# One gate-input buffer instead of two, and an eleventh slot in the ring of adjacency loads, in a two-layer gated graph network

## Chip, cores and metric

The kernel runs on one core of one Trainium2 chip. The metric is the device time of one execution in microseconds.

## The reference

x has 8192 rows of 64 features, adj is a dense float32 matrix of 8192 x 8192 (256 MB). Two layers of a gated graph network are computed, then a residual sum and a layer norm. Cut to what matters:

```python
def _ggc(x, adj, W, wih, whh, bih, bhh):
    m = adj @ (x @ W)
    gi = m @ wih.T + bih
    gh = x @ whh.T + bhh
    i_r, i_z, i_n = jnp.split(gi, 3, axis=-1)
    h_r, h_z, h_n = jnp.split(gh, 3, axis=-1)
    r = jax.nn.sigmoid(i_r + h_r)
    z = jax.nn.sigmoid(i_z + h_z)
    n = jnp.tanh(i_n + r * h_n)
    return (1.0 - z) * n + z * x
h = jax.nn.relu(_ggc(x, adj, W1, wih1, whh1, bih1, bhh1))
y = jax.nn.relu(_ggc(h, adj, W2, wih2, whh2, bih2, bhh2))
return _layernorm(x + y)
```

## The kernel before

The adjacency matrix is cut into 8 x 8 blocks of 1024 x 1024, and each block into 4 units of 1 MB; a unit is one load and 8 or 16 products on TensorE. Units stream through a ring of 10 slots in SBUF, and four further slots (`held`) keep the diagonal block, which is used once with x and later again with h. A unit of kind S or L multiplies its tiles with x and with h at once, so that most blocks are read once for both layers; the others (O and D with x, H and E with h) use one of the two. When the sum of a row of blocks is complete, VectorE puts it into partitions 0 to 63 of `gate_in`, ScalarE copies the row's old features into partitions 64 to 127 (`copy_v`), TensorE multiplies both with the gate weights (`gates`), and ScalarE, VectorE and GpSimd compute the new features. There are 17 such rows, 9 of the first layer (its first row of blocks in two halves) and 8 of the second. The order of all steps on every engine is fixed ahead by `order_steps`, a model of the run that also counts with the number of ring slots.

Of the kernel before, what the change touches and what calls it, by code (L numbers as in the profile page):

```python
# [6 lines left out]
ACT = mybir.ActivationFunctionType  # L7
# [4 lines left out]
D = 64  # L12
P = 128
CH = 1024
# [3 lines left out]
NQ = 4  # L18
JH = KT // 2
EPS = 1e-5  # L20
RING = 10


ROWS = [(0, (0,)), (0, (1,))] + [(q, (0, 1)) for q in range(1, NB)]
# [25 lines left out]
              FLUSH=2.9, CLOSE=2.9, OPEN=1.4, SUM=1.4, PRE=1.5, MIX=1.45, NORM=1.4, VAR=0.9, LAST=4.6,  # L50
              NEXT_X=0.8, KEEP_V=1.3, CENTER=2.5, ROOT=4.0, GATES=2.85, TURN=0.75)
# [117 lines left out]
def order_steps(units, groups, rows):  # L169
# [4 lines left out]
    def add(name, what, *on):  # L174
        needs[name, what.index] = list(on)

    def unit_end(n):
        return (("unit", n - 1),)
# [8 lines left out]
                *([(("SAVE", g.q + 1),)] if g.kind != "L" else []))  # L187
    for row in rows:
        i, l1 = row.index, row.layer == 0
        two = [(("GATES", i - 2),)] if i > 1 else []  # L190

        def one(name):
            return [((name, i - 1),)] if i and (name, i - 1) in needs else []

        if l1:
            if looked_ahead(row.q):
                add("OPEN", row, unit_end(row.open_end), *two, *one("OPEN"))
            else:
                add("ODD", row, unit_end(row.open_end), *two)
                add("OPEN", row, (("ODD", i), -0.6), *one("OPEN"))  # L200
            if i:
                add("SAVE", row, unit_end(row.end), *one("SAVE"))
                add("SUM", row, unit_end(row.end), (("OPEN", i),), *one("SUM"))
            add("V", row, *two, *one("V"), *([(("NEXT_X", i - 1), 2.0)] if row.q else []))
        else:
            add("CLOSE", row, unit_end(row.end), *two, *one("CLOSE"), *([(("FLUSH", groups[row.group - 1].index),)]
                if not groups[row.group - 1].closing else []))
            add("V", row, *two, (("RELU", row.q + 1),), *one("V"))
        summed = ("CLOSE", i) if row.layer else ("SUM" if i else "OPEN", i)
        flushed = [(("FLUSH", g.index),) for g in groups if l1 and g.pair in ("rz", "n") and g.last < row.end]  # L210
        add("GATES", row, (summed,), (("V", i),), *flushed, *one("SIG_Z"), *one("PRE"), *one("GATES"))
        add("SIG_R", row, (("GATES", i), -1.85), *one("PRE"), *one("SIG_R"))
        add("PRE", row, (("GATES", i), -0.95), (("SIG_R", i),), *one("TANH"), *one("PRE"))
        add("SIG_Z", row, (("GATES", i),), *one("MIX"), *one("SIG_Z"))
        add("KEEP_V", row, (("SIG_Z", i), -0.7), *one("KEEP_V"))
        add("TANH", row, (("PRE", i),), *one("MIX"), *one("TANH"))
        add("MIX", row, (("TANH", i),), (("KEEP_V", i), -0.7), *one("MIX"),
            *([(("RELU", i - 1),)] if 0 < i <= N1 else []), *([(("TURN", i - 1),)] if i > N1 else []))
        if l1:
            add("RELU", row, (("MIX", i),), *one("RELU"))  # L220
            add("SPREAD", row, (("RELU", i),), *one("SPREAD"))
            if i and row.q + 1 < NB:
                add("NEXT_X", row, (("KEEP_V", i),), (("V", i),))
        else:
            add("TURN", row, (("MIX", i),), *one("TURN"))
            add("NORM", row, (("TURN", i),), *one("NORM"))
            if row is rows[-1]:
                add("LAST", row, (("NORM", i),))
            else:
                add("CENTER", row, (("NORM", i),), *one("CENTER"))  # L230
                add("VAR", row, (("CENTER", i),), *one("VAR"))
                add("ROOT", row, (("VAR", i),), *one("ROOT"))
# [91 lines left out]
def gated_graph_layers(nc, adj_t, x_rows, x_pack, w_t, wih_t, whh_t, biases, out):  # L324
    units, groups, rows, steps = make_schedule()
# [4 lines left out]
    with ExitStack() as ctx:  # L330
        def sb(name, shape, dt=F32):
            return ctx.enter_context(nc.sbuf_tensor(name, shape, dt))
# [13 lines left out]

        h_keep = sb("h_keep", [P, NB, HALF])
        x_keep = sb("x_keep", [P, HALF])
        gate_in = sb("gate_in", [P, 2, CH])
        closing = sb("closing", [P, HALF])  # L350
        r_gate = sb("r_gate", [P, HALF])
        z_gate = sb("z_gate", [P, HALF])
# [16 lines left out]
        open_acc = [bank("open_acc0"), bank("open_acc1")]  # L369
        shared_acc = [bank("shared_acc0"), bank("shared_acc1")]  # L370
        r_acc, z_acc, ni_acc, nh_acc = bank("r_acc"), bank("z_acc"), bank("ni_acc"), bank("nh_acc")
        pairs = {"open": open_acc, "shared": shared_acc, "rz": [r_acc, z_acc], "n": [ni_acc, nh_acc]}
# [12 lines left out]
        odd_kept = sem("odd_kept")  # L385
# [28 lines left out]
        def own(h):  # L414
            return slice(h * D, (h + 1) * D)

        def cols(h):
            return slice(h * HALF, (h + 1) * HALF)
# [70 lines left out]
        def _(act):  # L489
# [2 lines left out]

            def move_odd(row):
                act.wait_ge(unit_used, row.open_end)
                if row.index > 1:
                    act.wait_ge(gates_ready, 3 * (row.index - 1))
                for h in row.halves:
                    act.activation(gate_in[0:D, row.index % 2, cols(h)], open_acc[h][D:P, :], ACT.Copy).then_inc(odd_kept, 1)

            def copy_v(row):  # L500
                if row.index > 1:
                    act.wait_ge(gates_ready, 3 * (row.index - 1))
                if row.layer:
                    act.wait_ge(h_ready, row.q + 2)
                else:
                    act.wait_ge(x_keep_loaded, 16 * (row.q + 1))
                source = h_keep[:, row.q, :] if row.layer else x_keep[:, :]
                for h in row.halves:
                    done = act.activation(gate_in[D:P, row.index % 2, cols(h)], source[own(h), :], ACT.Copy)
                done.then_inc(v_copied, 1)  # L510

            def sigmoid_r(row):
# [44 lines left out]
        def _(dve):  # L557
            done = [0]
# [38 lines left out]
            def sum_open(row):  # L597
                dve.wait_ge(unit_used, row.open_end)
                if looked_ahead(row.q):
                    dve.wait_ge(gates_ready, 3 * (row.index - 1))  # L600
                    dve.wait_ge(group_summed, ahead_summed(row.q))
                for h in row.halves:
                    m = gate_in[0:D, row.index % 2, cols(h)]
                    if looked_ahead(row.q):
                        ins = dve.tensor_tensor(m, open_acc[h][D:P, :], h_keep[own(h), row.q, :], ALU.add)  # L605
                        if h:
                            then_next(ins)
                if looked_ahead(row.q):
                    for h in row.halves:
                        m = gate_in[0:D, row.index % 2, cols(h)]  # L610
                        ins = dve.tensor_tensor(m, open_acc[h][0:D, :], m, ALU.add)
                else:
                    for h in row.halves:
                        m = gate_in[0:D, row.index % 2, cols(h)]
                        odd[0] += 1
                        dve.wait_ge(odd_kept, odd[0])
                        ins = dve.tensor_tensor(m, open_acc[h][0:D, :], m, ALU.add)
                ins.then_inc(open_summed, 1)
# [4 lines left out]
            def sum_row(row):  # L623
                dve.wait_ge(unit_used, row.end)
                dve.wait_ge(open_summed, row.index + 1)
                for h in row.halves:
                    m = gate_in[0:D, row.index % 2, cols(h)]
                    ins = dve.tensor_tensor(m, shared_acc[h][0:D, :], m, ALU.add)
                ins.then_inc(m_ready, 1)

# [12 lines left out]
            def close(row):  # L643
                g = groups[row.group]
                dve.wait_ge(unit_used, row.end)
                dve.wait_ge(gates_ready, 3 * (row.index - 1))
                dve.wait_ge(partial_saved, row.q + 1)
                before = [k.index for k in groups[:g.index] if k.q == g.q]
                dve.wait_ge(group_summed, before[-1] + 1 if before else 0) if before else None
                for h in range(2):  # L650
                    ins = dve.tensor_tensor(closing[own(h), :], pairs[g.pair][h][own(h), :], part[own(h), row.q, :], ALU.add)
                    if h:
                        then_next(ins)
                for h in range(2):
                    ins = dve.tensor_tensor(gate_in[0:D, row.index % 2, cols(h)], pairs[g.pair][h][own(1 - h), :],
                                            closing[own(h), :], ALU.add)
                ins.then_inc(group_summed, 1)

# [156 lines left out]
        def _(pe):  # L815
# [41 lines left out]
                done.then_inc(unit_used, 1)  # L857

            def gates(row):
                g_in = gate_in[:, row.index % 2, :]  # L860
                weights = w_gate[:, row.layer, :]
                i = row.index
                if i == 0:
# [94 lines left out]
```

## Time and profile before

| | before |
|---|---|
| time, median of 3 runs | 989.88 us (988.95 to 990.21) |
| the profiled execution: its time, its span | 990.65 us, 988.9 us |
| TensorE busy (matmul) | 947.2 us, 96% |
| VectorE, ScalarE, GpSimd busy | 255.2, 74.7, 74.9 us |
| moved by DMA | 393.09 MB, mean 398 GB/s |
| ring loads | 337 of 1024 KB, 17.2 us from issue to landing |
| held loads | 31 of 1024 KB, 16.4 us from issue to landing |

The span is the time from the first to the last recorded instruction of the profiled execution. PE is TensorE, DVE VectorE, ACT ScalarE, POOL GpSimd. A busy share is an average over the whole span; whether an engine or the DMA sets the pace has to be read stage by stage.

### The profile page before, as it was taken

To read this page: it belongs to the slowest core of one execution; us is meant where nothing else is said; L and a number is where in the kernel's file an instruction comes from. 1 tells how busy PE (TensorE), PEld (TensorE's weight loads), DVE (VectorE), ACT (ScalarE), POOL (GpSimd) and SP (SyncE) were. 2 spreads that over 40 slices of the span, in tenths; PEclk is the share of its full clock that TensorE was granted. 3 is DMA by queue.
4 is the path that set the end of the run, shared out by engine and by line. 5 is a ranking of instruction groups with operands and counts; after the bars stand their busy time and mean duration, and the time that the engine had idled before them with its cause. 6 is when DMAs were issued, how large, how long until landed. Compare 5 with 4: busy or idle time off the path is not lost.

```text
span 988.9 us, 10513 instructions
## 1 busy us (share of the span) xinstructions
PE 947.2 (96%) x4388; PEld 319.5 (32%) x4388; DVE 255.2 (26%) x426; ACT 74.7 (8%) x116; POOL 74.9 (8%) x86
## 2 busy tenths in 40 slices
PE   5689999999989999999999999999999999999994
PEld 1224433333323333333333333333333333333331
DVE  0022242114114103311411133012430121446366
ACT  1020020001001001000100010000110000112131
POOL 2000000000000000000000000000000000017345
PEclk9999999999999999999999999999999999999996
DMA  9999999999999999999979999999989999999980
GB/s 359 419 421 421 422 419 422 420 421 420 421 421 421 420 422 421 398 410 422 420 265 397 423 421 421 385 418 421 419 322 379 398 420 422 421 422 422 421 355 32
DMA packets 55757, 393.09 MB, mean 398 GB/s; under 512 B 6400, under 2 KB 6432, under 8 KB 8608
## 3 DMA queue, kind: packets, MB, share of 16 engines
q1 hardware_dynamic: 54288, 388.26, 95.3%
q0 software_dynamic: 1424, 4.17, 1.1%
q8 instruction: 36, 0.59, 0.2%
q14 instruction: 9, 0.07, 0.0%
HBM read 390.31 MB, written 2.10 MB: 397 GB/s over the span
## 4 chain that ended last, share of the span: by engine, by line
PE 80%; DMA 16%; DVE 2%; issue 1%; SPq 0%; ACT 0%; POOL 0%; POOLq 0%
PE shared_acc L855 35%; PE open_acc L855 21%; DMA ring<-adj_t 16%; PE ni_acc L855 5%; PE nh_acc L855 5%; PE r_acc L855 5%; PE z_acc L855 5%; PE ni_acc L885 2%; PE z_acc L891 2%; PE r_acc L882 1%; DVE hr L689 1%; PE z_acc L906 0%; POOL stats L792 0%; POOLq L330 0%; SPq L474 0%
## 5 line engine op out<-in xcount | busy, mean ns | idle before, releaser
L855 PE MATMUL shared_acc<-ring,hr 128*64 128x512 f32 x968 | 381.2, 593 | 0.4 <-DMA ring<-adj_t 0.4
L855 PE MATMUL shared_acc<-ring,xr 128*64 128x512 f32 x776 | 337.5, 592 | 1.4 <-DMA ring<-adj_t 1.4
L855 PE MATMUL open_acc<-ring,xr 128*64 128x512 f32 x896 | 209.2, 601 | 18.6 <-DMA ring<-adj_t 18.6
L855 PEld LDWEIGHTS shared_acc<-ring,xr 128*64 128x64 f32 x776 | 106.1, 137 | 211.9 <-issue 211.9
L855 PEld LDWEIGHTS shared_acc<-ring,hr 128*64 128x64 f32 x968 | 119.6, 137 | 35.8 <-issue 35.3
L855 PEld LDWEIGHTS open_acc<-ring,xr 128*64 128x64 f32 x896 | 68.6, 138 | 149.0 <-issue 148.7
L775 POOL TENSOR_TENSOR z_gate<-z_gate,x_keep 128x512 f32<-128x512 f32 (+1 forms) x9 | 11.4, 1268 | 820.5 <-ACT z_gate L525 820.5
L855 PE MATMUL open_acc<-held,xr 128*64 128x512 f32 x248 | 56.8, 594 | 4.9 <-DMA held<-adj_t 4.9
L518 ACT ACTIVATE r_gate<-r_acc,bias_sum 128x512 f32<-128x512 f32 (+1 forms) x17 | 11.7, 686 | 645.5 <-PE r_acc L882 645.5
L855 PE MATMUL open_acc<-ring,hr 128*64 128x512 f32 x256 | 56.9, 593 | 0.0
L689 DVE STREAM_TRANSPOSE hr<-h_keep 32x128 f32<-32x128 f32 x128 | 51.7, 404 | 7.2 <-ACT h_keep L540 5.6
L855 PE MATMUL r_acc<-ring,hr 128*64 128x512 f32 x168 | 51.8, 592 | 0.0
L855 PE MATMUL z_acc<-ring,hr 128*64 128x512 f32 x168 | 51.8, 592 | 0.0
L580 DVE TENSOR_TENSOR part<-r_acc,part 64x512 f32<-64x512 f32 x10 | 6.9, 688 | 157.9 <-PE z_acc L855 157.7
L580 DVE TENSOR_TENSOR part<-ni_acc,part 64x512 f32<-64x512 f32 x19 | 13.1, 689 | 132.9 <-PE nh_acc L855 132.5
L855 PE MATMUL ni_acc<-ring,hr 128*64 128x512 f32 x120 | 37.0, 593 | 0.0
L855 PE MATMUL nh_acc<-ring,hr 128*64 128x512 f32 x120 | 36.9, 592 | 0.0
L605 DVE TENSOR_TENSOR gate_in<-open_acc,h_keep 64x512 f32<-64x512 f32 x12 | 8.3, 693 | 96.6 <-PE open_acc L855 96.6
L855 PEld LDWEIGHTS open_acc<-held,xr 128*64 128x64 f32 x248 | 18.6, 137 | 41.3 <-issue 40.6
L855 PE MATMUL ni_acc<-held,hr 128*64 128x512 f32 x112 | 29.2, 594 | 1.0 <-DVE hr L689 1.0
L855 PEld LDWEIGHTS open_acc<-ring,hr 128*64 128x64 f32 x256 | 18.2, 137 | 35.6 <-issue 35.4
L855 PE MATMUL nh_acc<-held,hr 128*64 128x512 f32 x104 | 27.4, 592 | 0.0
(98 smaller groups left out, 567.4 us busy)
## 6 DMA issues: line engine op xcount, KB each, us to landing
ring<-adj_t SPq DMA_DIRECT2D x337, 1024.0 KB, 17.2
held<-adj_t SPq DMA_DIRECT2D x31, 1024.0 KB, 16.4
xr<-x_rows SPq DMA_DIRECT2D x8, 256.0 KB, 18.2
x_keep<-x_pack POOLq DMA_DIRECT2D x8, 256.0 KB, 7.2
out<-part POOLq DMA_DIRECT2D x7, 256.0 KB, 6.3
out<-part SPq DMA_DIRECT2D x1, 256.0 KB, 2.0
part<-wih_t POOLq DMA_DIRECT2D x2, 48.0 KB, 6.1
w_gate<-whh_t POOLq DMA_DIRECT2D x2, 48.0 KB, 6.4
```

Source lines behind the costliest of these rows:

```text
L518: act.activation(r_gate[lanes(row), :], r_acc[lanes(row), :], ACT.Sigmoid, bias=bias_sum[lanes(row), row.layer, 0:1]).then_inc(r_ready, 1)
L580: ins = dve.tensor_tensor(total, some, total, ALU.add)
L605: ins = dve.tensor_tensor(m, open_acc[h][D:P, :], h_keep[own(h), row.q, :], ALU.add)
L689: done = dve.transpose(hr[at:at + 32, row.q, tiles, d:d + 32], h_keep[h * D + d:h * D + d + 32, row.q, JH * at:JH * (at + 32)] .rearrange( ...
L775: pool.tensor_tensor(z_gate[lanes(row), :], z_gate[lanes(row), :], v_of(row), ALU.mult).then_inc(kept_v_ready, 1)
L855: done = pe.matmul(pairs[pair][h][own(to), :], (hr if by_h else xr)[:, u.chunk, j, :], tile_of(u, t, h), start=(u.n, at) in sum_begins, st ...
L882: done = pe.matmul(r_acc[own(h), :], weights[:, 0:D], g_in[:, cols(h)], start=True, stop=True)
L885: pe.matmul(ni_acc[own(h), :], weights[0:D, 2 * D:3 * D], g_in[0:D, cols(h)], start=True, stop=True)
L891: done = pe.matmul(z_acc[own(h), :], weights[:, D:2 * D], g_in[:, cols(h)], start=True, stop=True)
```

## The change

`gate_in` has one buffer in place of two: what writes it for row i waits for the gate products of row i - 1 (before: of row i - 2). The ring has 11 slots in place of 10. The order of steps is planned anew with both. The diff, whole:

```diff
--- before.py
+++ after.py
@@ -18,7 +18,7 @@
 NQ = 4
 JH = KT // 2
 EPS = 1e-5
-RING = 10
+RING = 11
 
 
 ROWS = [(0, (0,)), (0, (1,))] + [(q, (0, 1)) for q in range(1, NB)]
@@ -187,25 +187,25 @@
                 *([(("SAVE", g.q + 1),)] if g.kind != "L" else []))
     for row in rows:
         i, l1 = row.index, row.layer == 0
-        two = [(("GATES", i - 2),)] if i > 1 else []
+        freed = [(("GATES", i - 1),)] if i else []
 
         def one(name):
             return [((name, i - 1),)] if i and (name, i - 1) in needs else []
 
         if l1:
             if looked_ahead(row.q):
-                add("OPEN", row, unit_end(row.open_end), *two, *one("OPEN"))
+                add("OPEN", row, unit_end(row.open_end), *freed, *one("OPEN"))
             else:
-                add("ODD", row, unit_end(row.open_end), *two)
+                add("ODD", row, unit_end(row.open_end), *freed)
                 add("OPEN", row, (("ODD", i), -0.6), *one("OPEN"))
             if i:
                 add("SAVE", row, unit_end(row.end), *one("SAVE"))
                 add("SUM", row, unit_end(row.end), (("OPEN", i),), *one("SUM"))
-            add("V", row, *two, *one("V"), *([(("NEXT_X", i - 1), 2.0)] if row.q else []))
+            add("V", row, *freed, *one("V"), *([(("NEXT_X", i - 1), 2.0)] if row.q else []))
         else:
-            add("CLOSE", row, unit_end(row.end), *two, *one("CLOSE"), *([(("FLUSH", groups[row.group - 1].index),)]
+            add("CLOSE", row, unit_end(row.end), *freed, *one("CLOSE"), *([(("FLUSH", groups[row.group - 1].index),)]
                 if not groups[row.group - 1].closing else []))
-            add("V", row, *two, (("RELU", row.q + 1),), *one("V"))
+            add("V", row, *freed, (("RELU", row.q + 1),), *one("V"))
         summed = ("CLOSE", i) if row.layer else ("SUM" if i else "OPEN", i)
         flushed = [(("FLUSH", g.index),) for g in groups if l1 and g.pair in ("rz", "n") and g.last < row.end]
         add("GATES", row, (summed,), (("V", i),), *flushed, *one("SIG_Z"), *one("PRE"), *one("GATES"))
@@ -346,7 +346,7 @@
 
         h_keep = sb("h_keep", [P, NB, HALF])
         x_keep = sb("x_keep", [P, HALF])
-        gate_in = sb("gate_in", [P, 2, CH])
+        gate_in = sb("gate_in", [P, CH])
         closing = sb("closing", [P, HALF])
         r_gate = sb("r_gate", [P, HALF])
         z_gate = sb("z_gate", [P, HALF])
@@ -492,21 +492,21 @@
 
             def move_odd(row):
                 act.wait_ge(unit_used, row.open_end)
-                if row.index > 1:
-                    act.wait_ge(gates_ready, 3 * (row.index - 1))
+                if row.index:
+                    act.wait_ge(gates_ready, 3 * row.index)
                 for h in row.halves:
-                    act.activation(gate_in[0:D, row.index % 2, cols(h)], open_acc[h][D:P, :], ACT.Copy).then_inc(odd_kept, 1)
+                    act.activation(gate_in[0:D, cols(h)], open_acc[h][D:P, :], ACT.Copy).then_inc(odd_kept, 1)
 
             def copy_v(row):
-                if row.index > 1:
-                    act.wait_ge(gates_ready, 3 * (row.index - 1))
+                if row.index:
+                    act.wait_ge(gates_ready, 3 * row.index)
                 if row.layer:
                     act.wait_ge(h_ready, row.q + 2)
                 else:
                     act.wait_ge(x_keep_loaded, 16 * (row.q + 1))
                 source = h_keep[:, row.q, :] if row.layer else x_keep[:, :]
                 for h in row.halves:
-                    done = act.activation(gate_in[D:P, row.index % 2, cols(h)], source[own(h), :], ACT.Copy)
+                    done = act.activation(gate_in[D:P, cols(h)], source[own(h), :], ACT.Copy)
                 done.then_inc(v_copied, 1)
 
             def sigmoid_r(row):
@@ -597,21 +597,21 @@
             def sum_open(row):
                 dve.wait_ge(unit_used, row.open_end)
                 if looked_ahead(row.q):
-                    dve.wait_ge(gates_ready, 3 * (row.index - 1))
+                    dve.wait_ge(gates_ready, 3 * row.index)
                     dve.wait_ge(group_summed, ahead_summed(row.q))
                 for h in row.halves:
-                    m = gate_in[0:D, row.index % 2, cols(h)]
+                    m = gate_in[0:D, cols(h)]
                     if looked_ahead(row.q):
                         ins = dve.tensor_tensor(m, open_acc[h][D:P, :], h_keep[own(h), row.q, :], ALU.add)
                         if h:
                             then_next(ins)
                 if looked_ahead(row.q):
                     for h in row.halves:
-                        m = gate_in[0:D, row.index % 2, cols(h)]
+                        m = gate_in[0:D, cols(h)]
                         ins = dve.tensor_tensor(m, open_acc[h][0:D, :], m, ALU.add)
                 else:
                     for h in row.halves:
-                        m = gate_in[0:D, row.index % 2, cols(h)]
+                        m = gate_in[0:D, cols(h)]
                         odd[0] += 1
                         dve.wait_ge(odd_kept, odd[0])
                         ins = dve.tensor_tensor(m, open_acc[h][0:D, :], m, ALU.add)
@@ -624,7 +624,7 @@
                 dve.wait_ge(unit_used, row.end)
                 dve.wait_ge(open_summed, row.index + 1)
                 for h in row.halves:
-                    m = gate_in[0:D, row.index % 2, cols(h)]
+                    m = gate_in[0:D, cols(h)]
                     ins = dve.tensor_tensor(m, shared_acc[h][0:D, :], m, ALU.add)
                 ins.then_inc(m_ready, 1)
 
@@ -643,7 +643,7 @@
             def close(row):
                 g = groups[row.group]
                 dve.wait_ge(unit_used, row.end)
-                dve.wait_ge(gates_ready, 3 * (row.index - 1))
+                dve.wait_ge(gates_ready, 3 * row.index)
                 dve.wait_ge(partial_saved, row.q + 1)
                 before = [k.index for k in groups[:g.index] if k.q == g.q]
                 dve.wait_ge(group_summed, before[-1] + 1 if before else 0) if before else None
@@ -652,7 +652,7 @@
                     if h:
                         then_next(ins)
                 for h in range(2):
-                    ins = dve.tensor_tensor(gate_in[0:D, row.index % 2, cols(h)], pairs[g.pair][h][own(1 - h), :],
+                    ins = dve.tensor_tensor(gate_in[0:D, cols(h)], pairs[g.pair][h][own(1 - h), :],
                                             closing[own(h), :], ALU.add)
                 ins.then_inc(group_summed, 1)
 
@@ -857,7 +857,7 @@
                 done.then_inc(unit_used, 1)
 
             def gates(row):
-                g_in = gate_in[:, row.index % 2, :]
+                g_in = gate_in
                 weights = w_gate[:, row.layer, :]
                 i = row.index
                 if i == 0:
```

## Rows read from the trace of the kernel before

**Rows 1.** Windows: us, busy (count) of PE PEld DVE ACT POOL, clock, DMA share, GB/s
```profile
100.00:400.00 300.00, 295.08 (x1370) 101.72 (x1368) 76.97 (x135) 18.18 (x29) 7.45 (x8) 1.00 1.01 421
400.00:880.00 480.00, 479.29 (x2246) 160.15 (x2244) 99.34 (x174) 21.01 (x34) 6.79 (x7) 1.00 0.98 400
```
**Rows 2.** Waits of TensorE from 400 us on: total us, times, longest
```profile
PE r_acc L882 <- issue: 2.1, 1, 2.1
PE shared_acc L855 <- DMA ring<-adj_t: 0.7, 2, 0.4
```
**Rows 3.** Timeline of the last two rows: start us, us, instructions [idle before them]
```profile
955.39 1.27 ACT L509 ACTIVATE gate_in<-h_keep 64x512 f32<-64x512 f32 x2
...
962.95 1.08 PE L891 MATMUL z_acc<-gate_in,w_gate 128*64 128x512 f32 x4
...
965.23 0.72 ACT L535 ACTIVATE new<-work,bias 128x512 f32<-128x512 f32 x1
...
968.94 1.39 DVE L655 TENSOR_TENSOR gate_in<-shared_acc,closing 64x512 f32<-64x512 f32 x2
```

## The prediction

> The kernel streams 368 loads of 1 MB through one TensorE program, so either the DMA or TensorE sets the pace, stage by stage. Up to 400 us the DMA does: it is saturated at 421 GB/s while TensorE loses about 5 us after the first 100 us [rows 1]. A further slot holds more data but carries none faster, so nothing is to be gained there. From 400 to 880 us TensorE does: it is busy for 479.29 of 480 us, and the DMA, at 400 GB/s, now pauses because the ring is full [rows 1]. All that TensorE still loses to ring loads after 400 us is 0.7 us in two waits, the longest 0.4 us [rows 2]. An eleventh slot lets the loads run 1 MB further ahead and can remove those, no more.
>
> What the single buffer adds: ScalarE's copy and VectorE's closing sums of a row must wait for the last gate product of the row before, not of the one before that. In layer 1 rows stand tens of microseconds apart, so this costs nothing. The tightest place is the end. The last copy, 1.27 us at 955.39, can now only start behind the z products that end near 964.0 (962.95 + 1.08); behind ScalarE's sigmoids and tanh (965.23 + 0.72) it would run from about 965.95 to 967.2. The last gates also need the closing sums, which end at 970.33 (968.94 + 1.39) and already start behind those products; so the copy is ready some 3 us early [rows 3]. So the sum is -0.7 + 0 = -0.7 us, 989.2 us.
>
> The strongest way to the other side: the ring size and the new waits also feed the planner that fixes the order of steps; if it puts one more row's gates right behind its own last unit, TensorE would wait there as it now does once, 2.1 us [rows 2], and with no gain the time would be 992.0 us. Small shifts of order in either direction are likelier than that.
>
> I predict 989.2 us, range 988.0 to 990.9; chances 0.11 faster, 0.77 within 0.2%, 0.12 slower.

## The result and the profile after

| | before | after |
|---|---|---|
| time, median | 989.9 us | 988.82 us |
| ratio, 95% interval | | 0.9984 (0.9978 to 0.9990) |
| profiled execution: time, span | 990.65 us, 988.9 us | 987.07 us, 985.0 us |

The change made the kernel 0.16% faster: by the ratio 1.6 us (1.0 to 2.2), while the medians differ by 1.1 us. The order of the steps on TensorE, VectorE and GpSimd and the order of the loads are the same as before. On ScalarE nine of the 17 copies of old features into `gate_in` moved, that of the second row and those of the eight rows of the second layer: each now stands behind the tanh of the row before.

Windows of the kernel after, columns as in [rows 1]:

```profile
100.00:400.00 300.00, 295.39 (x1372) 101.42 (x1370) 77.55 (x136) 18.42 (x30) 7.44 (x8) 1.00 1.01 421
400.00:880.00 480.00, 480.00 (x2252) 159.44 (x2250) 98.97 (x172) 21.34 (x34) 7.92 (x8) 1.00 0.98 402
```

From 100 to 400 us little has changed: the DMA still runs at 421 GB/s and TensorE still lacks 4.6 us (before: 4.9). From 400 to 880 us TensorE is now busy without a break. The waits of TensorE from 400 us on (total us, times, longest) say it too; the wait for `ring<-adj_t` of [rows 2] is gone, the one ahead of the last gates is as it was:

```profile
PE z_acc L906 <- DVE fresh L680: 3.5, 1, 3.5
PE r_acc L882 <- issue: 2.1, 1, 2.1
```

TensorE's timeline at the first of the two places (start, us, instructions, idle before them), first before, then after:

```profile
561.50 7.04 PE L855 MATMUL open_acc<-held,xr 128*64 128x512 f32 x32
568.88 0.61 PE L855 MATMUL shared_acc<-ring,xr 128*64 128x512 f32 x1 [0.34 <-DMA ring<-adj_t]
```

```profile
560.81 7.04 PE L855 MATMUL open_acc<-held,xr 128*64 128x512 f32 x32
567.67 0.59 PE L855 MATMUL shared_acc<-ring,xr 128*64 128x512 f32 x1
```

The recorded idle is 0.34 us, but from the start of one group to the start of the next it took 7.38 us before and 6.86 after, 0.52 us more. Products overlap: the last one before a wait still counts as busy for its full 0.59 us, though the next could have started sooner. In this group the products start in pairs, two within 0.01 us, and a pair every 0.43 us (32 products in 6.86 us), so that without a wait the next pair comes 0.43 us after the last one; the difference of 0.16 us is nearly all of the 0.18 us by which 0.52 exceeds the recorded 0.34.

At the second place, ahead of the gates near 876 us, the same, first before, then after:

```profile
872.85 1.89 PE L855 MATMUL shared_acc<-ring,hr 128*64 128x512 f32 x8
875.11 1.94 PE L855 MATMUL shared_acc<-ring,hr 128*64 128x512 f32 x8 [0.37 <-DMA ring<-adj_t]
876.85 1.06 PE L882 MATMUL r_acc<-gate_in,w_gate 128*64 128x512 f32 x4
```

```profile
871.60 3.60 PE L855 MATMUL shared_acc<-ring,hr 128*64 128x512 f32 x16
875.03 1.03 PE L882 MATMUL r_acc<-gate_in,w_gate 128*64 128x512 f32 x4
```

The sixteen products took 4.00 us from their start to that of the gates before and 3.43 after: 0.57 us for a recorded idle of 0.37.

To keep the start and the end of the run out of it, the comparison goes by two fixed points of TensorE's program: the r gates of the row near 308 us and those of the last row. Before (timeline of TensorE; of the last row also its z products and the transposes of its result):

```profile
308.31 1.06 PE L882 MATMUL r_acc<-gate_in,w_gate 128*64 128x512 f32 x4
...
970.43 1.87 PE L882 MATMUL r_acc<-gate_in,w_gate 128*64 128x512 f32 x4 [2.14 <-issue]
...
974.10 1.08 PE L891 MATMUL z_acc<-gate_in,w_gate 128*64 128x512 f32 x4
978.70 1.09 PE L906 MATMUL z_acc<-ident,fresh 128*128 128x128 f32 x4 [3.52 <-DVE fresh L680]
```

After:

```profile
307.66 1.06 PE L882 MATMUL r_acc<-gate_in,w_gate 128*64 128x512 f32 x4
...
968.59 1.08 PE L882 MATMUL r_acc<-gate_in,w_gate 128*64 128x512 f32 x4 [2.13 <-issue]
...
970.62 1.08 PE L891 MATMUL z_acc<-gate_in,w_gate 128*64 128x512 f32 x4
975.23 0.72 PE L906 MATMUL z_acc<-ident,fresh 128*128 128x128 f32 x4 [3.53 <-DVE fresh L680]
```

The stretch between the two r gates took 662.12 us before and 660.93 after: -1.19 us, of which the two places above account for 0.52 + 0.57 = 1.09. The two profiled spans differ by 3.9 us: 0.65 of that is there by the first of these points, 1.19 lies between them, and 2.06 behind the second (988.9 - 970.43 = 18.47 against 985.0 - 968.59 = 16.41). The last part is TensorE's clock: the last gates took 4.75 us before (970.43 to 975.18) and 3.11 after (968.59 to 971.70), the transposes behind them 1.09 and 0.72. Windows of the kernel before and, under it, of the kernel after, show the granted clock in the first column behind the five engines:

```profile
971.00:972.00 1.00, 1.00 (x4) 0.00 (x0) 0.73 (x2) 0.00 (x0) 0.13 (x1) 0.50 0.55 209
972.00:973.00 1.00, 1.00 (x6) 0.31 (x8) 0.00 (x0) 0.67 (x1) 0.92 (x2) 0.50 0.00 0
```

```profile
969.00:970.00 1.00, 1.00 (x8) 0.21 (x8) 0.89 (x2) 0.30 (x1) 0.00 (x0) 1.00 0.69 262
970.00:971.00 1.00, 1.00 (x10) 0.20 (x4) 0.25 (x1) 0.39 (x1) 0.89 (x2) 1.00 0.00 0
```

In the profiled execution of before the last gates ran at 0.50 of the clock (1.2 GHz), in that of after at full clock (2.4 GHz), behind the same pause of 2.13 to 2.14 us. Whether that belongs to the change is a question for the experiments.

The price of the single buffer, on the timeline of the last two rows after (as [rows 3]):

```profile
961.11 1.08 PE L891 MATMUL z_acc<-gate_in,w_gate 128*64 128x512 f32 x4
...
963.39 0.72 ACT L535 ACTIVATE new<-work,bias 128x512 f32<-128x512 f32 x1
964.14 1.27 ACT L509 ACTIVATE gate_in<-h_keep 64x512 f32<-64x512 f32 x2
...
967.10 1.39 DVE L655 TENSOR_TENSOR gate_in<-shared_acc,closing 64x512 f32<-64x512 f32 x2
```

The last copy (L509) now runs behind the tanh and ends at 965.41, 3.1 us ahead of the end of the closing sums (968.49) that the gates also need.

### The profile page after: what moved, and what is told of

Read it like the earlier page. It is cut to its first block, busy times and chain, and to the rows that moved or that the text cites. A ratio compares the mean times of both kernels' runs of the same rounds, so it can differ in the third digit from the quotient of the medians.

```text
span 985.0 us, 10515 instructions
## 1 busy us (share of the span) xinstructions
PE 943.8 (96%) x4388; PEld 317.2 (32%) x4388; DVE 254.6 (26%) x426; ACT 74.7 (8%) x116; POOL 74.9 (8%) x86
## 4 chain that ended last, share of the span: by engine, by line
PE 83%; DMA 12%; DVE 2%; issue 1%; SPq 1%; POOL 1%; ACT 0%; POOLq 0%
PE shared_acc L855 36%; PE open_acc L855 22%; DMA ring<-adj_t 12%; PE ni_acc L855 6%; PE nh_acc L855 5%; PE r_acc L855 4%; PE z_acc L855 4%; PE z_acc L891 2%; PE ni_acc L885 2%; PE r_acc L882 1%; DVE hr L689 1%; PE z_acc L906 0%; SPq L474 0%; POOL stats L792 0%; SPq L478 0%
```

## The experiments

Theory A: the eleventh slot is the whole gain, by removing the two ring waits after 400 us. Rival B: the gain comes from the single buffer, by the later copies on ScalarE or by the last gates and their clock, and the ring's depth does not matter.

**One buffer, ring left at 10 slots**

```diff
 (the whole change, and then)
-RING = 11
+RING = 10
```

> One gate_in buffer, ring left at 10 slots. Theory A (the eleventh slot is the whole gain: it removes two ring waits, at 568 and 875 us, each with a refill of the product pipeline behind it): time as before, 989.9 us, ratio 1.000 within 0.05%; TensorE's two ring waits after 400 us stay (0.7 us) and the stretch from the gates at 308 us to the gates at 877 us stays 568.5 us. Rival B (the gain comes from the single buffer, through ScalarE's copies being later, or through the last gates and their clock): ratio 0.998 to 0.999 as with the whole change, the two waits stay.

Measured: 990.31 us median, ratio 1.0001 (0.9991 to 1.0012). The stretch from the gates at 308 us to those at 877 us took 568.88 us (before: 568.54), that to the last gates 662.46, and the ring waits after 400 us stayed:

```profile
PE shared_acc L855 <- DMA ring<-adj_t: 0.9, 2, 0.6
```

As A expected; B's 0.998 to 0.999 lies below the interval. The stretch is 0.34 us longer than before, and that arose at the first wait, for which TensorE idled 0.56 us instead of 0.34; from one profile of each it cannot be told whether that is more than scatter. In the timing the buffer alone is worth nothing and costs nothing, within 0.1%.

**Ring of 11, two buffers kept**

```diff
-RING = 10
+RING = 11
-        closing = sb("closing", [P, HALF])
+        closing = x_keep
-        work = sb("work", [P, HALF])
+        work = r_gate
```

> Ring of 11 slots with the two gate_in buffers kept; the 4 KB per partition come from two tiles laid onto others (closing onto x_keep, work onto r_gate), nothing is left out. Theory A: about 1.1 us less than before (0.7 us of waits and twice 0.2 us of refill), ratio 0.9989 or so, no ring wait after 400 us, the stretch from the gates at 308 us to those at 877 us 567.4 us. Rival B: ratio 1.000, as before, whatever the waits in the middle do.

Measured: 988.86 us median, ratio 0.9983 (0.9974 to 0.9992). Its windows and the two gates:

```profile
400.00:880.00 480.00, 480.00 (x2252) 159.44 (x2250) 99.66 (x173) 22.23 (x36) 7.31 (x8) 1.00 0.98 402
```

```profile
308.30 1.06 PE L882 MATMUL r_acc<-gate_in,w_gate 128*64 128x512 f32 x4
...
969.21 1.08 PE L882 MATMUL r_acc<-gate_in,w_gate 128*64 128x512 f32 x4 [2.13 <-issue]
```

No ring wait after 400 us; the stretch from the gates at 308 us to those at 877 us took 567.35 us (A: 567.4), and that to the last gates 660.91 us, 1.21 less than before: the whole of what the full change gives there. B falls. And here the clock did fall in the last gates, although the ring has 11 slots:

```profile
971.00:972.00 1.00, 1.00 (x8) 0.00 (x0) 0.00 (x0) 0.01 (x1) 1.00 (x1) 0.50 0.00 0
972.00:973.00 1.00, 1.00 (x6) 0.29 (x4) 0.73 (x1) 0.00 (x0) 0.92 (x2) 0.50 0.00 0
```

**Ring of 9, two buffers**

```diff
-RING = 10
+RING = 9
```

> The kernel before with a ring of 9 slots. Theory A: the loads run 1 MB less ahead in each pause of the full ring, 1 MB at 421 GB/s is 2.49 us, so the waits near 568 and 875 us grow by up to 2.49 us each and the time by up to 5.0 us, to 992 to 995 us (ratio 1.002 to 1.005); no change before 400 us. Rival B: the ring's depth does not matter, 989.9 us within 0.5 us.

Measured: 994.54 us median, ratio 1.0051 (1.0036 to 1.0066). The gates' stretch was 307.82 to 975.63, 667.81 us, 5.69 more than before. TensorE's waits from 400 us on:

```profile
PE shared_acc L855 <- DMA ring<-adj_t: 1.6, 3, 0.6
PE open_acc L855 <- DMA held<-adj_t: 1.6, 3, 0.6
PE open_acc L855 <- DMA ring<-adj_t: 1.4, 3, 0.6
```

The time is at the upper end of what A expected, its form is not what A expected: not two waits that grew, but nine of at most 0.6 us, 4.6 us in all. On TensorE's timeline three of them stand in a row:

```profile
563.66 1.94 PE L855 MATMUL open_acc<-held,xr 128*64 128x512 f32 x8 [0.54 <-DMA held<-adj_t]
566.15 1.94 PE L855 MATMUL open_acc<-held,xr 128*64 128x512 f32 x8 [0.55 <-DMA held<-adj_t]
568.63 1.94 PE L855 MATMUL open_acc<-held,xr 128*64 128x512 f32 x8 [0.55 <-DMA held<-adj_t]
```

These units start 2.48 to 2.49 us apart, the time of one load (1 MB at 421 GB/s is 2.49 us); without waits four of them took 6.86 us, 1.72 each. Once the lead is used up, each unit waits a little for its own load, until units come that take longer than their loads (16 products take 3.43 us). Before 400 us the ring of 9 lost no more than the ring of 10: from 100 to 400 us the waits for loads were 2.5 + 1.1 + 0.3 us, with 10 slots 2.6 + 1.1 + 0.3.

## Why the prediction was right

**The main cause.** The kernel became faster, by 0.16% (ratio 0.9984, 0.9978 to 0.9990), because the eleventh slot lets the loads run 1 MB further ahead while TensorE sets the pace, and two late loads, near 568 and 875 us, no longer make TensorE wait. Between two fixed points of TensorE's program, the products with the gate weights of the row near 308 us and those of the last row, the time fell by 1.19 us, and 1.09 of it at these two loads. With the eleventh slot alone and both buffers kept the same stretch fell by 1.21 us, and the kernel took 988.86 us against 989.96 (ratio 0.9983, 0.9974 to 0.9992); with the single buffer alone and 10 slots 990.31 us (1.0001, 0.9991 to 1.0012). With 9 slots it took 994.54 us (1.0051, 1.0036 to 1.0066).

**The stages.** The prediction held that up to 400 us the DMA sets the pace and a deeper ring gives nothing there. That was right: from 100 to 400 us the DMA ran at 421 GB/s with 10 slots and with 11, and TensorE's waits for loads there were 4.0 us with 10 slots, 3.7 after the change, 3.9 with the eleventh slot alone and 3.9 with 9. The loss of about 5 us that the prediction named holds another 1.0 us, of waits for the features that VectorE rearranges, which are not the DMA's. It held that from 400 us on only 0.7 us of waits are left to be won. These are the waits that went: TensorE, busy for 479.29 of 480 us before, was busy for all 480 after.

**The size of the gain.** The prediction took the gain as the idle time of the two waits, 0.7 us. That term was too small: between the gates near 308 us and the last gates TensorE's program took 662.12 us before and 660.93 after, 1.19 us less. A wait costs more than the idle that stands beside it. At the first one 0.34 us of idle was recorded, and the start-to-start time across it fell by 0.52 us; at the second 0.37 and 0.57. The last pair of products ahead of a wait counts as busy for its full 0.59 us, where without the wait the next pair starts after 0.43 us. So the two waits were worth 1.09 us and not 0.7, nearly all of the 1.19. What the timing gives beyond that, 1.6 us by the ratio, is not shown to be an effect of the change: 1.2 lies within the interval of 1.0 to 2.2. By the Trainium skill's "Perfetto Trace Analysis" (Tensor Engine Instruction) the end of a TensorE instruction in a trace is an estimate and its start is recorded; the start-to-start times here are what shows the missing part.

**The price.** The prediction held that waiting for the gates of the row before costs nothing, as the last copy would be ready some 3 us before the closing sums. Right: after the change that copy ended at 965.41 and the closing sums at 968.49, with the last gates waiting 2.13 us as before (2.14). The single buffer alone left the time as it was (ratio 1.0001, 0.9991 to 1.0012); its stretch between the gates, 662.46 us against 662.12, was longer at one load (0.56 us of idle in place of 0.34), not by a wait for the buffer.

**The way to the other side** was that the planner, fed with the new ring size and waits, might put another row's gates right behind its own last unit, for 2.1 us. It did not happen: TensorE's order of steps is the same in all these kernels (on ScalarE nine copies moved), and the wait of 2.1 us ahead of the last gates stands once in each.

**The profiled spans mislead.** They differ by 3.9 us, more than the timing allows. 2.06 us of that lie behind the last gates, where TensorE was granted 0.50 of its clock before and 1.00 after. This does not follow from the change: with the eleventh slot alone the clock fell to 0.50 in the last gates too, with 9 slots it did not, and the pause ahead of them was 2.13 to 2.14 us each time. The time from the last gates to the end was 18.47 us before, 18.26 with the single buffer alone and 18.39 with the slot alone, where the clock fell, and 16.41 after and 16.77 with 9 slots, where it held through those gates. Before and with the slot alone, where the clock fell in both, the spans differ by 1.3 us (988.9 against 987.6), close to the 1.21 between the gates. Another 0.65 us had arisen by 308 us; at the first gates it was 0.63 (56.36 us before, 55.73 after), at the next 0.3. With the slot alone the first gates came at 56.34 and with the single buffer alone at 56.42, so that neither part shows it. The times carry such a difference too: among the 21 executions after the change, the ten at a mean granted clock of 0.994 to 0.996 took 987.07 to 987.82 us and the eleven at 0.991 to 0.993 took 988.82 to 989.52, with none between. The median, 988.82, is the lowest of the second group, so that its lying 0.4 us from the forecast 989.2 owes something to luck.

**What stays open.** Why the clock fell in the last gates of some executions and not of others is not shown. Whether a twelfth slot would give anything was not tried; with 11 no wait for a ring load is left after 400 us, so nothing in the trace asks for one.

## What to carry to other kernels

Here a deeper ring was worth what TensorE still waited for loads in the stages where the DMA itself had pauses (400 GB/s), and nothing where the DMA was saturated (421 GB/s). Read both sides of it stage by stage, and take the cost of a wait from start to start rather than from the idle beside it. Depth is also not symmetric around such a point: here one slot more gave 1.2 us between the gates and one slot less cost 5.7, so a ring that just suffices should not be shortened for other buffers without counting the lead.

## What the runs showed of the hardware that was not expected

The clock of the last gates differed between executions of nearly the same TensorE program: behind the same pause of 2.13 to 2.14 us it fell to 0.50 (1.2 GHz) in three of the five profiled kernels and stayed at 1.00 (2.4 GHz) in two. The last gates took 4.52 to 4.75 us where it fell and 3.11 where it stayed; from their start to the end of the run it was 18.26 to 18.47 us against 16.41 to 16.77, a difference of 1.5 to 2.1 us. The Trainium skill's "TensorE: Matmul & The Clock Gate" (Part 1) states these two levels and that recent activity sets them; the traces agree on the levels, and what decided between them here no run shows. That difference is more than the 1.2 us that the change gains between the gates, so the spans of two single profiles could not have settled it.
